# Context transposed once for two attentions, two relu parts with their bias on VectorE, and three smaller moves

**Profiler page.** The page is one execution under the profiler, slowest core; times in us unless marked ns, Lnnn a source line. Parts: engine busy times, 40 slices in busy tenths (PEclk is TensorE's granted clock), DMA queues, the critical chain, the costliest instruction groups (busy, mean ns, idle before and its releaser), DMA issues. The chain is left out here.

```text
span 3908.5 us, 88762 instructions
## 1 busy us (share of the span) xinstructions
PE 3547.8 (91%) x30921; PEld 3043.2 (78%) x30931; DVE 2527.1 (65%) x6735; ACT 2741.8 (70%) x6945; POOL 1582.1 (40%) x1904
## 2 busy tenths in 40 slices
PE   5999999999999857499999999999999968887989
PEld 4888888888888723378888888888888848887989
DVE  5666666666666469656566656566566645598866
ACT  6888888888888567366666666666666633487767
POOL 4767777677776512033333333333333330000000
PEclk9999999999999979799999999999999988998999
DMA  2010010100110022500000000000000014432333
GB/s 75 21 42 29 31 39 30 41 29 31 39 31 29 23 82 85 182 20 28 28 28 28 28 28 28 29 28 28 31 29 28 28 39 162 147 108 81 119 110 118
DMA packets 178715, 209.36 MB, mean 54 GB/s; under 512 B 13153, under 2 KB 151137, under 8 KB 178274
## 3 DMA queue, kind: packets, MB, share of 16 engines
q1 hardware_dynamic: 178274, 203.68, 16.3%
HBM read 133.37 MB, written 70.25 MB: 52 GB/s over the span
## 5 line engine op out<-in xcount | busy, mean ns | idle before, releaser
L1117 POOL TENSOR_TENSOR a_probs<-a_exps,a_inv_sums 128x512 f32<-128x512 f32 x512 | 538.8, 1052 | 853.0 <-DVE a_inv_sums L1097 852.6
L677 POOL TENSOR_TENSOR a_probs<-a_exps,a_inv_sums 128x512 f32<-128x512 f32 x512 | 542.8, 1066 | 339.4 <-DVE a_inv_sums L646 337.8
L624 DVE CUSTOM_DVE_ANT_0 a_scores_masked<-a_ps_scores,a_minus_mask 128x256 f32<-128x256 f32 x1024 | 390.9, 419 | 342.1 <-PE a_ps_scores L411 249.6
L992 ACT ACTIVATE a_exps<-a_ps_scores,a_minus_max 128x256 f32<-128x256 f32 x1024 | 479.4, 477 | 160.9 <-DVE a_minus_max L1073 160.9
L537 ACT ACTIVATE a_exps<-a_scores_masked,a_minus_max 128x256 f32<-128x256 f32 x1024 | 516.7, 512 | 66.5 <-DVE a_minus_max L624 65.5
L986 ACT COPY a_pT<-a_ps_pT 128x512 f32<-128x512 f32 x512 | 302.4, 591 | 282.7 <-PE a_ps_pT L933 280.5
L531 ACT COPY a_pT<-a_ps_pT 128x512 f32<-128x512 f32 x512 | 300.7, 587 | 137.3 <-PE a_ps_pT L448 134.0
L1073 DVE TENSOR_REDUCE a_minus_max<-a_ps_scores 128x2 f32<-128x512 f32 x512 | 344.9, 677 | 30.0 <-PE a_ps_scores L898 28.9
L933 PE MATMUL a_ps_pT<-c_ident,a_probs 128*128 128x128 f32 x2048 | 328.2, 283 | 3.4 <-POOL a_probs L1117 3.4
L448 PE MATMUL a_ps_pT<-c_ident,a_probs 128*128 128x128 f32 x2048 | 320.0, 282 | 0.0
L933 PEld LDWEIGHTS a_ps_pT<-c_ident,a_probs 128*128 128x128 f32 x2048 | 219.5, 140 | 87.6 <-issue 47.9
(11 more groups left out here) (347 smaller groups left out, 12275.2 us busy)
## 6 DMA issues: line engine op xcount, KB each, us to landing
a_ctx<-in_ctx SPq DMA_DIRECT2D x64, 256.0 KB, 3.3
x<-a_x_new SPq DMA_DIRECT2D x64, 256.0 KB, 2.1
xn<-a_xn_new SPq DMA_DIRECT2D x64, 256.0 KB, 2.1
f1u_xT_hi<-xT_dram SPq DMA_DIRECT2D x64, 256.0 KB, 2.6
f1u_xT_lo<-xT_dram SPq DMA_DIRECT2D x64, 256.0 KB, 2.9
a_x<-in_x SPq DMA_DIRECT2D x32, 256.0 KB, 3.7
a_x_res<-in_x SPq DMA_DIRECT2D x32, 256.0 KB, 3.0
f0u_xn<-xn SPq DMA_DIRECT2D x16, 512.0 KB, 3.8
```

What stands on the lines that cost most here:

```text
L624: nc.vector.tensor_tensor_reduce(out=scores_masked[:, s % MB, qt, :], in0=ps_scores[s % SC][:, qt, :], in1=minus_mask[:, qt, :], scale=1.0 ...
L677: nc.gpsimd.tensor_tensor(probs[:, (STEPS * b.n + s - 1) % PB], exps[:, r % EB], inv_sums[:, r % SB, :].unsqueeze(2).broadcast_to([P, TT, S]),
L992: nc.scalar.activation(exps[:, s % EB, qt, :], ps_scores[(STEPS * b.n + s) % SC][:, qt, :], ACT.Exp, bias=minus_max[:, s % SB, qt:qt + 1], ...
L1117: nc.gpsimd.tensor_tensor(probs[:, r % PB], exps[:, r % EB], inv_sums[:, r % SB, :].unsqueeze(2).broadcast_to([P, TT, S]), ALU.mult).then_ ...
```

**Old kernel.**

| what | value |
|---|---|
| time, median of 3 | 3906.03 us (3905.98 to 3906.93) |
| profiled execution | 3910.33 us, its span 3908.5 us |
| TensorE busy | 3547.8 us (91% of the span) |
| VectorE, ScalarE, GpSimd busy | 2527.1, 2741.8, 1582.1 us |
| masked attention, 60 to 700 us: TensorE / VectorE / ScalarE busy | 615.85 / 423.24 / 541.17 of 640 us |
| wide attention, 2100 to 2600 us: TensorE / VectorE / ScalarE busy | 495.25 / 302.31 / 336.45 of 500 us |
| granted TensorE clock in these two stretches | 1.00 |

**Task.**

```python
def _L0_xattn_ref(q, k, v, mask, Wq, Wk, Wv, Wd, W1, b1, W2, b2, g1, be1, g2, be2):   # k = v = context
    score = einsum('bhqd,bhkd->bhqk', heads(q @ Wq), heads(k @ Wk)) / scale + mask
    z = merge(einsum('bhqk,bhkd->bhqd', softmax(score), heads(v @ Wv))) @ Wd
    x = layernorm(z, g1, be1) + q
    ff = relu(x @ W1 + b1) @ W2 + b2
    return layernorm(ff + x, g2, be2)

x = x + tanh(g_xattn[0]) * _L0_xattn_ref(_layernorm(x), ctx, ctx, ...)
x = x + tanh(g_ffn[0]) * _L0_ffn_ref(_layernorm(x), ...)      # int8 fake quantization, one scale over all of h
x = x + tanh(g_xattn[1]) * _L1_xattn_ref(_layernorm(x), ctx, ctx, Wq, Wk, Wv, Wo)
x = x + tanh(g_ffn[1]) * _L1_ffn_ref(_layernorm(x), ...)      # 16-bit fake quantization, global scales
```

**Change tried.** In masked attention the feed-forward parts H0 and H3 no longer add their bias by a matmul of a row of ones. VectorE takes the maximum of the PSUM tile and minus the bias, a scalar per partition, and writes both halves of the result; ScalarE no longer takes part in these two. Since max(u, -b) + b = relu(u + b), the missing b times W2 is added once to the row b2 in the preamble. The running absolute maximum of the stage's output moves from slot 6 to slot 10.

The transposed context, split in halves, is also stored to DRAM by masked attention, and wide attention loads it from there and no longer transposes it. In the down projection of the first feed-forward, two of six column tiles are quantized by ScalarE and four by VectorE. In the second feed-forward, the running maxima become one column for each batch, reduced once at the end.

```diff
-    MUL_G2, BE1_XN, MUL_G1, ADD_XN, ADD_BE2, ADD_B2, MAXIMUM = 0, 7, 10, 11, 1, 14, 6
+    MUL_G2, BE1_XN, MUL_G1, ADD_XN, ADD_BE2, ADD_B2, MAXIMUM = 0, 7, 10, 11, 1, 14, 10
+    FOLDED = (0, 3)
...
+                @block.tensor
+                def _(pe):
+                    pe.wait_ge(tiles_loaded, 16)
+                    pe.wait_ge(ident_done, 1)
+                    nc.tensor.transpose(ps_cols[:, 0:FT], b1_tiles[:], ident[0:FT, 0:FT]).then_inc(b1_turned, 1)
+                    pe.wait_ge(b1_copied, 1)
+                    pe.wait_ge(loaded["W2"], 16)
+                    folded = [k for g in FOLDED for k in (2 * g, 2 * g + 1)]
+                    for k in folded:
+                        last = nc.tensor.matmul(ps_b[:, 0:D], b1_cols[:, k:k + 1].broadcast_to([P, P]), stage["W2"][:, k, :],
+                                                start=k == folded[0], stop=k == folded[-1])
+                    last.then_inc(b1_full, 1)
...
+                    dve.wait_ge(b1_turned, 1)
+                    nc.vector.tensor_copy(b1_cols[:], ps_cols[:, 0:FT]).then_inc(b1_copied, 1)
+                    nc.vector.tensor_scalar(b1_minus[:], ps_cols[:, 0:FT], -1.0, None, ALU.mult)
+                    dve.wait_ge(rows_loaded, 16 * len(rows))
+                    dve.wait_ge(b1_full, 1)
+                    nc.vector.tensor_tensor(rows["b2"][:], ps_b[:, 0:D], rows["b2"][:], ALU.add)
...
+                    if b.on(1):
+                        sp.wait_ge(done["CT"], b.at(1)(1, 1))
+                        for half in range(2):
+                            sp.dma_start(cT_dram[half, b.batch(1)], raw(cT[half][:])).then_inc(cT_stored, 16)
...
                 def hidden(out, tile0):
                     for j in range(2):
                         c = slice((tile0 + j) * P, (tile0 + j + 1) * P)
-                        nc.tensor.matmul(out[:, j * S:(j + 1) * S], b1_rows[:, c], ones[:, :], start=True, stop=False)
+                        if tile0 // 2 not in FOLDED:
+                            nc.tensor.matmul(out[:, j * S:(j + 1) * S], b1_rows[:, c], ones[:, :], start=True, stop=False)
                         last = matmul_split(nc, out[:, j * S:(j + 1) * S],
                                             [((w1[0][:, k, c], w1[1][:, k, c]), (x5T[0][:, k, :], x5T[1][:, k, :]))
-                                             for k in range(DT)], start=False)
+                                             for k in range(DT)], start=tile0 // 2 in FOLDED)
                     return last
...
                     elif m == "CT":
                         act.wait_ge(full["K"], at(1, 0))
                         act.wait_ge(full["V"], at(1, 0))
+                        act.wait_ge(cT_stored, at(32, 0))
                         nc.scalar.copy(cT[0][:, :, :], whole(m)).then_inc(hi[m], 1)
...
-                            if slot == s and b.on(off) and m not in ("V", "O", "Y"):
+                            if slot == s and b.on(off) and m not in ("V", "O", "Y") + tuple(f"H{g}" for g in FOLDED):
...
+                    if m in [f"H{g}" for g in FOLDED]:
+                        first = 2 * int(m[1])
+                        dve.wait_ge(full[m], at(1, 1))
+
+                        dve.wait_ge(full["Y"], at(1, 0))
+                        for j in range(2):
+                            nc.vector.tensor_scalar(hT[0][:, first + j, :], whole(m)[:, j], b1_minus[:, first + j:first + j + 1], None,
+                                                    ALU.max).then_inc(hi[m], 1)
+                        dve.wait_ge(hi[m], at(2, 2))
+                        for j in range(2):
+                            ins = nc.vector.scalar_tensor_tensor(hT[1][:, first + j, :], whole(m)[:, j], b1_minus[:, first + j:first + j + 1],
+                                                                 raw(hT[0][:, first + j, :]), ALU.max, ALU.subtract)
+                        ins.then_inc(done[m], 1)
...
-    granules = [(0, "K3", 0, 0), (1, "V2", 0, 1), (2, "Q3", 0, 0), (3, "V3", 0, 1), (4, "XT", 1, 0), (5, "CT", 1, 1),
+    granules = [(0, "K3", 0, 0), (1, "V2", 0, 1), (2, "Q3", 0, 0), (3, "V3", 0, 1), (4, "XT", 1, 0),
...
-                        sp.wait_ge(full["CT"], b.at(0)(1, 1))
-                        sp.dma_start(ctx[:, b.par()], ctx_tiles[b.batch(2)]).then_inc(ctx_loaded[b.par()], 16)
+                        sp.wait_ge(full[LAST_K], b.at(0)(1, 1))
+                        sp.wait_ge(full[LAST_V], b.at(0)(1, 1))
+                        sp.dma_start(raw(cT[0][:, b.par()]), cT_dram[0, b.batch(2)]).then_inc(cT_hi_loaded[b.par()], 16)
+                        sp.dma_start(raw(cT[1][:, b.par()]), cT_dram[1, b.batch(2)]).then_inc(cT_lo_loaded[b.par()], 16)
...
-                    if m == "CT":
-                        pe.wait_ge(ctx_loaded[par], b.alternate(off)(16))
-                        last = transposes(out, ctx[:, par])
-                    elif m == "XT":
+                    if m[0] in "KV":
+                        pe.wait_ge(cT_hi_loaded[par], b.alternate(off)(16))
+                        pe.wait_ge(cT_lo_loaded[par], b.alternate(off)(16))
+                    if m == "XT":
...
-                        pe.wait_ge(done["CT"], at(1, 1))
-                        last = project(out, wk, cT, 2 * int(m[1]))
+                        last = project(out, wk, [half[:, par] for half in cT], 2 * int(m[1]))
...
+                    def quantize(n):
+                        if n >= 2:
+                            act.wait_ge(hb_done, n - 1)
+                        nc.scalar.activation(h8[:, n % 2, OWN:IT], h[:, OWN:IT, n * S:(n + 1) * S], ACT.Copy, bias=0.0,
+                                             scale=inv_sh).then_inc(h8_act_done, 1)
+
+                    quantize(0)
+                    quantize(1)
                     for n in range(B):
                         act.wait_ge(h8_done, n + 1)
+                        act.wait_ge(h8_act_done, n + 1)
                         if n >= 2:
                             act.wait_ge(full, n - 1)
                         nc.scalar.copy(hb[:, n % 2], h8[:, n % 2]).then_inc(hb_done, 1)
+                        if n + 2 < B:
+                            quantize(n + 2)
...
-                            nc.vector.tensor_scalar(h8[:, n % 2], h[:, :, (n + 2) * S:(n + 3) * S], inv_sh, None, ALU.mult).then_inc(h8_done, 1)
+                            nc.vector.tensor_scalar(h8[:, n % 2, 0:OWN], h[:, 0:OWN, (n + 2) * S:(n + 3) * S], inv_sh, None, ALU.mult).then_inc(h8_done, 1)
...
-                        def gated_maximum(n, h):
-                            dve.wait_ge(out_done, 2 * n + h + 1)
-                            if n >= 2:
-                                dve.wait_ge(a_run_done, n - 1)
-                            nc.vector.tensor_reduce(a_max[:, n % 2, h:h + 1], part(2 * n + h), axis=AX.XY, op=ALU.max,
+                        def gated_maximum(q):
+                            dve.wait_ge(out_done, q + 1)
+                            nc.vector.tensor_reduce(a_max[:, q:q + 1], part(q), axis=AX.XY, op=ALU.max,
                                                     apply_absolute_value=True).then_inc(a_max_done, 1)
 
                         for n in range(B):
                             gated(2 * n)
                             dve.wait_ge(full, n + 1)
-                            if n >= 2:
-                                dve.wait_ge(u_run_done, n - 1)
-                            nc.vector.tensor_reduce(u_max[:, n % 2:n % 2 + 1], ps_u[n % 2][:], axis=AX.XY, op=ALU.max,
+                            nc.vector.tensor_reduce(u_max[:, n:n + 1], ps_u[n % 2][:], axis=AX.XY, op=ALU.max,
                                                     apply_absolute_value=True).then_inc(u_max_done, 1)
-                            gated_maximum(n, 0)
+                            gated_maximum(2 * n)
                             gated(2 * n + 1)
-                            if n == 1:
-                                dve.wait_ge(u_max_done, 1)
-                                dve.wait_ge(a_max_done, 2)
-                                nc.vector.tensor_copy(u_running[:], u_max[:, 0:1]).then_inc(u_run_done, 1)
-                                nc.vector.tensor_copy(a_running[:], a_max[:, 0]).then_inc(a_run_done, 1)
-                            elif n >= 2:
-                                dve.wait_ge(u_run_done, n - 1)
-                                dve.wait_ge(a_run_done, n - 1)
-                                dve.wait_ge(u_max_done, n)
-                                dve.wait_ge(a_max_done, 2 * n)
-                                nc.vector.tensor_tensor(u_running[:], u_running[:], u_max[:, (n - 1) % 2:(n - 1) % 2 + 1],
-                                                        ALU.max).then_inc(u_run_done, 1)
-                                nc.vector.tensor_tensor(a_running[:], a_running[:], a_max[:, (n - 1) % 2], ALU.max).then_inc(a_run_done, 1)
-                            gated_maximum(n, 1)
```

(71 more changed lines are left out.)

**Effect.** Change in run time: +1.1%.

The changed kernel takes 3948.89 us (median of 4, 3944.75 to 3952.63) against 3906.33 us: slower, by a ratio of 1.0106 [1.0094, 1.0118]. The profiled execution has a span of 3942.9 us.

The account below looks back on a forecast made before the run. TensorE was taken to bound masked and wide attention, VectorE the changed feed-forward phases. 15 - 1 + 13 + 7 + 5 = 39 us, counted as 36 for uncovered waits, gave 3870 us, range 3845 to 3893.

Parts of the forecast that it names:

- The step that failed: Masked attention: ScalarE and VectorE work moved with the bias matmuls falls in slots 0 and 3, covered by TensorE's backlog; unpriced.
- The removed bias matmuls: Masked attention: four bias matmuls fewer per batch, at 0.12 us from start to start, over 32 batches: 15 us gained.
- The moved maximum: Masked attention, slot 6 to 10: the wait at slot 8 goes, about as much comes at slot 12; 0 us, give or take 15.
- The preamble: Before the masked attention loop: the added preamble work costs about 1 us.
- The parts that gain: Outside masked attention: wide attention 13 us, first feed-forward's down projection 7 us, second feed-forward 5 us, all gained.
- Wide attention without its context transposes: Wide attention: the context's four transposes go, taken as 0.4 us with the changeover, over 32 batches: 13 us gained.
- The down projection: First feed-forward: VectorE loses a third of 1.01 us, at most 11 us; ScalarE becomes as long, so 7 us gained.
- The maxima by column: Second feed-forward: two 128x1 operations and their waits leave VectorE in each of 30 batches: 5 us gained.
- The strongest rival: Masked attention loses 48 us to held-back scores, against 39 gained elsewhere and there: about 3915 us; slower given 0.06.

Follow-up runs that it names:

- both edits undone: Changed kernel with all relu parts as before, no folded-bias preamble, and the running maximum back in slot 6: 3892.30 us, 0.9956 of before.

**Why the prediction was wrong.**

The prediction said 3870 us, faster. The changed kernel takes 3948.9 us against 3906.3 us, ratio 1.0106 [1.0094, 1.0118].

**Main cause.** Each batch of masked attention is worked through in 16 slots, and VectorE has a fixed order in each. One of the two relu parts moved to VectorE (H0) was put in slot 0, ahead of the tiny reciprocal of the softmax sums. GpSimd takes these reciprocals, then scales and shifts y, and VectorE's residual addition in slot 2 needs that y. So the addition came later: it waited 0.61 us for y, began just behind a GpSimd operation and not just ahead of it, and took 1403 ns on average, not 732 ns. The score maximum stands behind it in VectorE's order, and TensorE waited for that in slot 4, 1.45 us on average, where it had not waited before. Shown by one run: with only the order in slot 0 changed (reciprocal first, then H0), the same work on every engine takes 3900.1 us, 49 us less, and the addition takes 0.73 us again. With the other part (H3) alone on VectorE the kernel takes 3903.5 us; with no part there 3898.8 us.

**The step that failed** was that the ScalarE and VectorE work moved with the bias matmuls "falls in slots 0 and 3, where TensorE's backlog covers it"; it was priced at nothing. TensorE's scores in slots 0 and 2 indeed get no new wait. What was not followed is the reciprocal, 0.15 us long, to its reader GpSimd and from there back to VectorE two slots later. The runs put 49 us in the place of that nothing.

**The clock was left out.** In masked attention, between 100 and 1300 us, TensorE ran at full clock before. After the change it fell to half clock (0.50) behind 11 of the 27 new waits at slot 4, 18.8 us by the sum of (1 - granted). With the reciprocal moved but the maximum still in slot 10 such stretches follow the 1.41 us wait at slot 12, again 11 and 18.7 us; the removed matmuls had been expected to give 15. The Trainium skill (TensorE: Matmul & The Clock Gate, Part 1) says that the activity gate grants either full or half clock and nothing between. The trace agrees: single microseconds inside a stretch read 0.50.

**The removed bias matmuls** were priced by the distance between starts, 15 us. That is near: with the reciprocal first and the maximum back in slot 6 the kernel takes 3880.8 us, and its masked loop is 12 us shorter than with all relu parts on ScalarE and TensorE and the maximum in slot 6 (1271.8 against 1283.6 us).

**The moved maximum** was forecast at 0, give or take 15. The wait of 1.11 us at slot 8 became 1.41 us at slot 12. With the relu parts as before, the move costs 6.5 us (3898.8 against 3892.3 us), inside that margin; with the reciprocal first, 19 us (3900.1 against 3880.8 us), outside it, as the longer wait then also brings half clock. The forecast set the old wait against "0.39 us of gap" ahead of the scores of slot 12; that figure is the duration of those matmuls, and the trace lists no wait there. It also took 0.52 us for what a 128x1 operation of VectorE takes by itself. In 31 of 32 batches this operation, two inputs in SBUF, ran against a GpSimd operation that had started 0.54 us earlier, and ended within 0.02 us of that one's end; in the batch where none ran beside it, it took 0.16 us.

**The preamble** was forecast at 1 us and costs 5.9 us to the first scores: the four bias products in full float32 take 3.78 us with the loop waiting for them, and the split halves of the weights were ready about 1.4 us later.

**The parts that gain.** Wide attention without its context transposes was forecast at 13 us and is 20 us shorter in the traces. From the transposes of the probabilities to the next scores it was 1.02 us with the context's transposes between and 0.58 us without, 0.44 x 32 = 14 us; the pair of slots behind it is 0.11 us shorter too (6.30 to 6.19 us from scores to scores), 3.5 us more; the rest is not explained. The down projection was forecast at 7 us and gives 4.3 us in this trace (73.2 to 68.9 us from the first quantization to the last cast; 2.1 to 4.6 us in the traces of the seven kernels that have it): ScalarE became the limit with 1.46 + 0.72 us per batch. The maxima by column were forecast at 5 us and give 0.6 us (176.2 to 175.6 us from the first maximum to the next phase's first matmul): sixty removed operations of 0.15 us each were listed in time that VectorE's neighbouring long operations filled anyway; its busy time was 155.0 of 155 us before and 154.0 after.

**The size of the miss.** From 3870 to 3949 us are 79 us. The order in slot 0 accounts for 49, the moved maximum with its half clock for 19, the preamble for 5 and the matmuls for 3; the parts that gain came out as forecast in their sum. These are differences of single pairs of runs, so the sum is an estimate.

**The strongest rival**, as the prediction named it, had the maximum in slot 10 and the relu operations on VectorE both hold back the scores, 1.5 us more wait per batch, 3915 us. It had the right sign: the waits rose from 1.13 to 2.83 us per batch (28.3 us over 25 batches, 67.9 over 24). Most of that comes from the relu part in slot 0. It was given 6%.

**What to carry to other kernels.**

When work is moved onto an engine that runs in program order, ask which small operation now stands behind it and who waits for that one, through the other engines and back, before calling the slot idle. If the small operation is ready earlier, put it first. A wait of TensorE may cost more than its length, since half clock can follow it; so compare the granted clock of the same stage before adding up matmul times.

**What the runs showed of the hardware.**

VectorE's residual addition (128x512, two inputs in SBUF) and GpSimd's multiplication of the probabilities do not run freely side by side: the one that starts second takes longer. Where GpSimd's had started 0.2 us earlier, the addition took 1.40 us and not 0.73 us, and GpSimd's 1.05 us; where the addition had started 0.16 us earlier, as before the change and with the reciprocal first, it took 0.73 us, and GpSimd's 1.47 us and not 1.04 us. The Trainium skill (SBUF — State Buffer, SBUF: two separate sides) calls the port pair of the two an exclusive lock that whoever starts first keeps for the whole instruction. The traces agree on who pays; the second one's extra time is most of the overlap, not all of it (0.67 of 0.86 us, 0.43 of 0.57 us). So a shift of 0.4 us between the two decides which engine pays.

Waits of TensorE of 1.4 to 1.8 us were followed by half clock in some batches and not in others: 11 stretches between 100 and 1300 us with two relu parts on VectorE and the reciprocal first, 7 with H3 alone there, 3 with the relu parts undone, each with a wait of 1.41 us in most batches at slot 12. One wait of 1.31 us in each of two other traces was followed by half clock too; the waits of 1.10 to 1.18 us, once per batch before the change and with both edits undone, were followed by none. What tells the batches apart was not tried.
